# Routing weights of a mixture-of-experts stage: from a matrix product into PSUM to a DMA through DRAM into SBUF

## The chip, the core and the metric

One core of one Trainium2 chip runs the whole program in one launch. The metric is device time in microseconds of one execution; lower is better. The kernel before takes 859.91 us (median of three runs, 859.44 to 859.96).

## The reference, cut to what matters

4096 tokens of width 128 go through four gated blocks, each of which adds to `x`. The change lies in the second block, a mixture of 32 small experts (inner width 64) of which each token takes 8:

```python
scores = sigmoid(h @ gate_w.T)                 # h: layer norm of x
# choose 4 of 8 groups, then 8 of 32 experts; tkw = chosen scores / their sum * 2.5
combine = (one_hot(tki, 32) * tkw[..., None]).sum(1)          # [token, 32]
g = silu(einsum('th,eih->tei', h, w_gate))
u = einsum('th,eih->tei', h, w_up)
routed = einsum('tei,ehi->th', g * u * combine[:, :, None], w_down)
shared = (silu(h @ sh_gate.T) * (h @ sh_up.T)) @ sh_down.T
out = routed + shared
```

All 32 experts are computed for every token; `combine` is zero for those not chosen. The first block is a top-2 mixture over 8 experts, the third an attention of 16 heads in 64 sequences of 64, the fourth an MLP with ternary weights.

## The kernel before

The first block runs alone (lines 1553 to 1638 on TensorE), in 39 tiles of 256 gathered rows; the first pair of the mixture comes after it, at 246 us. The other three blocks run as a pipeline over 8 chunks of 512 tokens: in step `i` of a loop of 11, chunk `B = i` is in the mixture, `C = i-1` at the start of the attention, `D = i-2` at its end and in the first half of the MLP, and `E = i-3` in the MLP's second half. Each engine has this loop written out by hand (from line 1831 on TensorE, 1467 on VectorE, 946 on ScalarE, 728 on GpSimd), with an inner loop of `e = 0..16`: 16 pairs of experts and the shared one, `n = 17*c + e` counting over all chunks. The table `S` at line 440 says at which `e` each piece of the other chunks is put in; what has no place beside a pair (most of the attention's scores, softmax and weighted sum) stands after the loop over `e`, as the chunk's end. Each engine runs its list in order, and semaphores join the lists.

A pair `e` has two experts of width 64 side by side, so that 128 partitions hold the inner dimension and the free dimension holds the 512 tokens:

- TensorE, `gate_up` (line 1661): the gate product into one PSUM bank and the up product into another, three fp16 matmuls of 512 columns each (a value is a high and a low fp16 half).
- ScalarE, `silu` (880): `b_silu`, from the gate's bank.
- VectorE, `pair` (1368): `b_su` = up bank times `b_silu` (line 1374), and then `b_act` = `SPREAD` times `b_su` (line 1378).
- ScalarE, `act_hi` (887), and GpSimd, `low_part` (631): the two fp16 halves `b_ah` and `b_al` of `b_act`.
- TensorE, `down` (1686), three pairs later (`LAG`): 12 matmuls of 128 columns into `ps_out`.

`SPREAD` is the routing weight of each token, laid on the 64 partitions of its expert. TensorE makes it per pair: `spread` (1678) multiplies a constant selector `sel` (built on GpSimd at lines 614 to 620) with `b_cT`, the transposed weights in two fp16 halves, into one PSUM bank:

```python
at_least(pe, b_act_ready, NP * c + e)
w = sel[:, e, :, :].rearrange("p a b -> p (a b)")
pe.matmul(SPREAD, w, b_cT[:, c % 2, :], start=True, stop=True).then_inc(b_spread_ready, 1)
```

There is one such bank, so the matmul waits until VectorE has read the bank for the pair before. TensorE does `gate_up(e)`, `down(e-3)`, `spread(e)` and then that `e`'s pieces of the other chunks. The gate and up products share three banks in turn (`GU`, line 451).

`b_cT` of chunk `B+1` is made during chunk `B`: `route` on TensorE and `score` on ScalarE at `e` = 12, the top-k on VectorE at 12 and 13 (`route_groups`, `route_mask`, `route_top`), the transpose `comb_T` on TensorE at 15, the high half on ScalarE (`comb_hi`, line 873, at 14) and the low half on VectorE (`comb_lo`, 1362, at 14).

SyncE issues all DMAs but the row gathers, which GpSimd issues. In the pipeline its list (lines 557 to 564) holds the loads of context chunks (`load_ctx`, line 548, into `cxC_f`) and the stores of the result (`store`, 553).

Of the kernel before, what the change touches and what calls it, by code (L numbers as in the profile page):

```python
# [33 lines left out]
P = 128  # L34
CT = 512
# [62 lines left out]
def build_flamingo(nc, x_d, ctxT_d, g_xattn_d, g_ffn_d, wg_d, bg_d, w1_d, b1_d, w2_d, b2_d,  # L98
# [12 lines left out]
    LAG = 3  # L111
    V9 = DK + 1

    with ExitStack() as ctx:
# [45 lines left out]
        sel = sb("sel", [P, PAIRS, 2, SEQ], F16)  # L160
# [111 lines left out]
        b_cT = sb("b_cT", [P, 2, CT], F16)  # L272
# [9 lines left out]
        b_ch_ready = sem("b_ch_ready")  # L282
        b_cl_ready = sem("b_cl_ready")
        b_g_ready = sem("b_g_ready")
        b_up_ready = sem("b_up_ready")
        b_spread_ready = sem("b_spread_ready")
# [102 lines left out]
        y_slots = nc.dram_tensor("y_slots", (NTILE * ROWS, P), F32).ap()  # L389

# [34 lines left out]
        N_CONST = 13  # L425
# [7 lines left out]
        def xchunk(c):  # L433
# [11 lines left out]
                 route=12, score=12, groups=12, mask=13, top=13, comb_T=15, comb_hi=14, comb_lo=14, gather=8)  # L445
# [5 lines left out]
        GU, SPREAD = (ps4[:, 2, :], ps4[:, 0, :], ps4[:, 3, :]), ps4[:, 1, :]  # L451
# [11 lines left out]
        def g_bank(n):  # L463

            return GU[2 * (n % NP) % 3]

        def u_bank(n):

            return GU[(2 * (n % NP) + 1) % 3]
# [30 lines left out]
        def _(sp):  # L500
# [55 lines left out]

            load_ctx("C", 0)
            load_ctx("C", 1)
            for i in range(2, NC):
                load_ctx("C", i)  # L560
                store(i - 2)
            for c in (NC - 2, NC - 1):
                store(c)
# [4 lines left out]
        def _(pool):  # L568
            steps = [0]

            def step(ins):
# [28 lines left out]
            step(pool.memset(b_cT[2 * E32:P, :, :], 0.0))  # L600
# [12 lines left out]

            step(pool.memset(sel[:, :, :, :], 0.0))
            step(pool.affine_select(out=sel[:, :, :, :], in_=sel[:, :, :, :], compare_op=ALU.not_equal,
                                    fill=1.0 / WSCALE, base=0, pattern=[[-2, PAIRS], [-1, 2], [0, SEQ]],
                                    channel_multiplier=1))
            pool.affine_select(out=sel[:, :, :, :], in_=sel[:, :, :, :], compare_op=ALU.not_equal,
                               fill=1.0 / WSCALE, base=-E32, pattern=[[-2, PAIRS], [-1, 2], [0, SEQ]],
                               channel_multiplier=1).then_inc(const_ready, 1)  # L620
# [137 lines left out]
        def _(act):  # L758
# [114 lines left out]
            def comb_hi(c):  # L873
                act.wait_ge(b_combT_ready, c + 1)
                at_least(act, b_spread_ready, PAIRS * (c - 1))
                at_least(act, b_cl_ready, c - 1)
                act.activation(b_cT[0:E32, c % 2, :], m("comb_T")[0:E32, :], ACT.Copy, scale=ROUTED_SCALE)\
                   .then_inc(b_ch_ready, 1)
# [65 lines left out]
            comb_hi(0)  # L944

            for i in range(NC + 3):
                B, C, D, E = i, i - 1, i - 2, i - 3
                for e in range(NP):
                    if has(B):
                        if (B, e) != (0, 0):  # L950
                            silu(B, e)
                        if e >= 1:
                            act_hi(B, e - 1)
                    if has(E) and S["gelu_hi"] <= e < S["gelu_hi"] + 2:
                        gelu_hi(E, e - S["gelu_hi"])
                    if has(D):
                        if e == S["probs_T3"]:
                            probs_copy(D, 3)
                        if e == S["o_hi"]:
                            o_hi(D)  # L960
                    if has(C):
                        if e == S["normalise_C"]:
                            normalise(nC, C)
                        if e == S["C_hi"]:
                            norm_hi(nC, C)
                        if e == S["ctx_hi"]:
                            ctx_hi("C", C)
                        if e == S["q_act"]:
                            query(C)
                        if e == S["k_act"]:  # L970
                            key(C)
                    if has(D):
                        if e == S["normalise_D"]:
                            normalise(nD, D)
                        if e == S["D_hi"]:
                            norm_hi(nD, D)
                    if has(B + 1):
                        if S["weigh"] <= e < S["weigh"] + TOP:
                            weigh(B + 1, e - S["weigh"])
                        if e == S["normalise_B"]:  # L980
                            normalise(nB, B + 1)
                        if e == S["B_hi"]:
                            norm_hi(nB, B + 1)
                        if e == S["score"]:
                            score(B + 1)
                        if e == S["comb_hi"]:
                            comb_hi(B + 1)
# [17 lines left out]
        def _(dve):  # L1005
# [356 lines left out]
            def comb_lo(c):  # L1362
                dve.wait_ge(b_ch_ready, c + 1)
                at_least(dve, b_spread_ready, PAIRS * (c - 1))
                STT(out=b_cT[E32:2 * E32, c % 2, :], in0=m("comb_T")[0:E32, :], scalar=ROUTED_SCALE,
                    in1=b_cT[0:E32, c % 2, :], op0=ALU.mult, op1=ALU.subtract).then_inc(b_cl_ready, 1)

            def pair(c, e):
# [4 lines left out]
                if e < PAIRS:  # L1373
                    TT(b_su[:, n % 2, :], u_bank(n), b_silu[:, n % 2, :], ALU.mult).then_inc(b_u_used, 1)  # L1374
                    dve.wait_ge(b_u_used, n + 1)
                    dve.wait_ge(b_spread_ready, PAIRS * c + e + 1)
                    at_least(dve, b_al_ready, n - 1)
                    TT(b_act[:, n % 2, :], SPREAD, b_su[:, n % 2, :], ALU.mult).then_inc(b_act_ready, 1)  # L1378
# [86 lines left out]
            comb_lo(0)  # L1465

            for i in range(NC + 3):
                B, C, D, E = i, i - 1, i - 2, i - 3
                chain.restart()
                for e in range(NP):  # L1470
# [27 lines left out]
                    if has(B + 1):  # L1498
# [11 lines left out]
                        if e == S["comb_lo"]:  # L1510
                            comb_lo(B + 1)
# [13 lines left out]
        def _(pe):  # L1525
# [128 lines left out]
            def comb_T(c):  # L1654
                take(BANK["comb_T"], b_cl_ready, c + 1)
# [69 lines left out]
            def scores(c, p, part):  # L1725
# [12 lines left out]
                elif p == 2:  # L1738
                    if has(c - 1):
                        pe.wait_ge(d_g_ready, FC * (c - 1) + 3)  # L1740
                    elif has(c + 1):
                        pe.wait_ge(b_act_ready, NP * (c + 1) + PAIRS)
# [58 lines left out]
            def d_hidden(c, k):  # L1801
                if k in (0, 3):
                    take(0, d_g_ready, FC * c + k + 1)
                else:
                    pe.wait_ge(c_pT_copied, BP * c + 3)
                    if has(c + 2):
                        pe.wait_ge(b_act_ready, NP * (c + 2) + PAIRS)
# [23 lines left out]
            for i in range(NC + 3):  # L1831
                B, C, D, E = i, i - 1, i - 2, i - 3
                for e in range(NP):
                    if has(C) and e == S["scores0"]:
                        scores(C, 0, 0)
                    if has(B):
# [4 lines left out]
                        if e < PAIRS:  # L1841
                            spread(B, e)
# [110 lines left out]
```

## Time and profile before

| | us |
|---|---|
| median of 3 runs (range) | 859.91 (859.44 to 859.96) |
| the profiled execution's own time | 861.11 |
| its span, first to last instruction | 859.4 |
| TensorE busy (share) | 666.9 (78%) |
| VectorE busy (share) | 606.2 (71%) |
| ScalarE busy (share) | 504.6 (59%) |
| GpSimd busy (share) | 456.6 (53%) |

Durations of instructions come from the one profiled execution. PE is TensorE, PEld its weight loads, DVE is VectorE, ACT ScalarE, POOL GpSimd, SP SyncE; a trailing q is an engine's own queue of instructions, where it issues DMAs. L1378 is line 1378 of the kernel before.
### The profile page before, as it was taken

Reading aid. Unit: us, or ns where it says so; the run is one execution under the profiler, and the core shown is the slowest. Engines: PE = TensorE matmul, PEld = TensorE weight load, DVE = VectorE, ACT = ScalarE, POOL = GpSimd, SP = SyncE. Lnnn points to the kernel's source line nnn. Section 1 sums busy time; section 2 is a strip of 40 time slices with the busy share of each in tenths; the row PEclk is TensorE's granted clock in tenths of the full one; section 3 lists DMA queues with packets and bytes.
Section 4 is the critical chain, followed back from the end, with each engine's and each line's share of the span. In section 5 each row is a group of like instructions: output and inputs, shape, how many; then the busy total and the mean of one; then the engine's idle time right before and its main releaser. Section 6 shows DMA issues by size and latency. Waiting matters only on the chain.

```text
span 859.4 us, 20637 instructions
## 1 busy us (share of the span) xinstructions
PE 666.9 (78%) x7452; PEld 464.0 (54%) x7452; DVE 606.2 (71%) x1362; ACT 504.6 (59%) x913; POOL 456.6 (53%) x445
## 2 busy tenths in 40 slices
PE   6047988996079696897899689789789978998663
PEld 6045777775036354564566366466456645666352
DVE  4994887865167678779769778867976876775540
ACT  2645775663246383674686487387468647565533
POOL 6538875750648385277269339519726723633122
PEclk9999999999569999999899899899989989997675
DMA  9522562362100000000001001000000000000000
GB/s 305 178 60 60 158 179 73 79 73 57 31 19 17 10 14 22 5 14 23 5 2 41 12 1 29 20 5 27 22 5 2 26 1 2 25 3 5 10 13 13
DMA packets 32098, 35.34 MB, mean 41 GB/s; under 512 B 5152, under 2 KB 26144, under 8 KB 31232
## 3 DMA queue, kind: packets, MB, share of 16 engines
q1 hardware_dynamic: 27456, 24.71, 9.4%
q0 software_dynamic: 4544, 9.32, 4.9%
q8 instruction: 63, 1.03, 0.5%
q14 instruction: 35, 0.29, 0.1%
HBM read 24.70 MB, written 9.31 MB: 40 GB/s over the span
## 4 chain that ended last, share of the span: by engine, by line
PE 44%; DVE 27%; issue 9%; POOL 8%; ACT 7%; DMA 3%; SPq 0%; DVEq 0%; ACTq 0%; POOLq 0%
PE ps L1528 7%; PE ps L1529 6%; PE ps L1530 6%; DVE b_act L1378 3%; PE ps L1751 3%; DVE b_su L1374 3%; POOL b_al L636 3%; PE ps L1758 2%; PE ps L1684 2%; POOL stage L685 2%; DVE stage L1237 2%; PE ps_out L1528 2%; ACT w L912 2%; PE ps_misc L1778 2%; PE ps_out L1529 2%
## 5 line engine op out<-in xcount | busy, mean ns | idle before, releaser
L636 POOL TENSOR_TENSOR b_al<-b_act,b_ah 128x512 f16<-128x512 f32 x136 | 157.5, 1161 | 116.1 <-ACT b_ah L891 115.4
L884 ACT ACTIVATE b_silu<-ps 128x512 f32<-128x512 f32 x136 | 80.5, 592 | 68.2 <-PE ps L1530 67.4
L663 POOL DMA_INDIRECT a_rows<-x_rows,slot_token x78 | 94.0, 1205 | 46.7 <-issue 17.6
L1374 DVE TENSOR_TENSOR b_su<-ps,b_silu 128x512 f32<-128x512 f32 x128 | 88.0, 688 | 41.5 <-ACT b_silu L884 25.5
L891 ACT ACTIVATE b_ah<-b_act 128x512 f16<-128x512 f32 x136 | 85.1, 625 | 34.6 <-DVE b_act L1378 32.5
L1528 PE MATMUL ps_out<-wdn,b_ah 128*128 128x128 f16 x544 | 101.9, 224 | 2.8 <-POOL b_al L636 2.3
L1378 DVE TENSOR_TENSOR b_act<-ps,b_su 128x512 f32<-128x512 f32 x128 | 88.5, 692 | 19.0 <-POOL b_al L636 11.6
L1529 PE MATMUL ps_out<-wdn,b_ah 128*128 128x128 f16 x544 | 101.7, 224 | 0.0
L1530 PE MATMUL ps_out<-wdn,b_al 128*128 128x128 f16 x544 | 101.5, 223 | 0.0
L1684 PE MATMUL ps<-b_cT,sel 128*128 128x512 f16 x128 | 50.7, 396 | 53.6 <-DVE b_act L1378 52.1
L685 POOL DMA_INDIRECT stage<-y_slots,idx_u x64 | 61.6, 963 | 35.5 <-DMA y_slots<-a_y 23.5
L843 ACT ACTIVATE a_r<-ps,b1T 128x256 f32<-128x256 f32 x156 | 61.4, 476 | 20.9 <-PE ps L1530 17.1
L625 POOL TENSOR_TENSOR C_rstd<-C_var_eps,half_pow 128x4 f32<-128x4 f32 x8 | 8.3, 1035 | 112.6 <-DVE C_var_eps L1064 112.6
L1528 PEld LDWEIGHTS ps_out<-wdn,b_ah 128*128 128x128 f16 x544 | 54.6, 100 | 21.5 <-issue 6.6
L1529 PEld LDWEIGHTS ps_out<-wdn,b_ah 128*128 128x128 f16 x544 | 54.6, 100 | 15.1 <-issue 2.0
L1528 PE MATMUL ps<-w,stage 128*128 x312 | 55.4, 219 | 6.7 <-DVE stage L1237 5.2
L1528 PE MATMUL ps<-B_hi,wgu_u 128*128 128x512 f16 x136 | 54.4, 400 | 4.9 <-ACT w L917 3.3
L1530 PEld LDWEIGHTS ps_out<-wdn,b_al 128*128 128x128 f16 x544 | 54.6, 100 | 0.0
L1235 DVE CAST stage<-a_r 128x1024 f16<-128x1024 f32 x39 | 28.3, 726 | 37.3 <-ACT a_r L843 37.1
L1417 DVE TENSOR_REDUCE c_max<-ps 128x16 f32<-128x1024 f32 x32 | 39.1, 1222 | 21.9 <-PE ps L1751 21.9
L716 POOL TENSOR_TENSOR w<-w 128x512 f16<-128x512 f32 x32 | 36.3, 1157 | 34.0 <-ACT w L935 33.9
L1529 PE MATMUL ps<-B_lo,wgu_u 128*128 128x512 f16 x136 | 54.3, 399 | 0.0
(309 smaller groups left out, 2029.0 us busy)
## 6 DMA issues: line engine op xcount, KB each, us to landing
y_slots<-a_y SPq DMA_DIRECT2D x39, 128.0 KB, 1.9
stage<-a_w SPq DMA_DIRECT2D x2, 1024.0 KB, 11.2
x_rows<-a_rows SPq DMA_DIRECT2D x8, 256.0 KB, 2.3
cxC_f<-ctxT SPq DMA_DIRECT2D x8, 256.0 KB, 3.0
out<-a_r SPq DMA_DIRECT2D x8, 256.0 KB, 2.4
a_rows<-x_rows,slot_token POOLq DMA_INDIRECT x78
a_r<-ctxT SPq DMA_DIRECT2D x1, 1024.0 KB, 5.4
cbuf<-ctxT SPq DMA_DIRECT2D x1, 1024.0 KB, 9.7
```

The costliest lines, as they stand in the source:

```text
L636: pool.tensor_tensor(b_al[:, n % (LAG + 1), :], b_act[:, n % 2, :], b_ah[:, n % (LAG + 1), :], ALU.subtract).then_inc(b_al_ready, 1)
L663: pool.indirect_dma_start(a_rows[:, k % 4, h, :], None, x_rows, at)\
L685: pool.indirect_dma_start(a_yg[:, k, j, :], None, y_slots, at).then_inc(a_gathered, 16)
L843: act.activation(a_r[:, k % 2, f, :], h_bank(k, f), ACT.Relu, bias=b1T[:, bass.ds(expert * FC + f, 1)], scale=1.0 / WSCALE)\
L884: act.activation(b_silu[:, n % 2, :], g_bank(n), ACT.Silu, scale=1.0 / WSCALE)\
L891: act.activation(b_ah[:, n % (LAG + 1), :], b_act[:, n % 2, :], ACT.Copy).then_inc(b_ah_ready, 1)
L1374: TT(b_su[:, n % 2, :], u_bank(n), b_silu[:, n % 2, :], ALU.mult).then_inc(b_u_used, 1)
L1378: TT(b_act[:, n % 2, :], SPREAD, b_su[:, n % 2, :], ALU.mult).then_inc(b_act_ready, 1)
L1528: pe.matmul(out, w[0], x[0], start=start, stop=False, skip_group_check=shared)
L1529: pe.matmul(out, w[0], x[1], start=False, stop=False, skip_group_check=shared)
L1530: return pe.matmul(out, w[1], x[0], start=False, stop=stop, skip_group_check=shared)
L1684: pe.matmul(SPREAD, w, b_cT[:, c % 2, :], start=True, stop=True).then_inc(b_spread_ready, 1)
```

## The change

The weights of a chunk are stored to DRAM once, in fp32, and SyncE loads them from there for each pair, each expert's row 64 times over, into one of four tiles of 128 x 512 in SBUF (the free half of `stage`). VectorE's second product reads that tile. `spread`, `sel`, `comb_lo` and the low half of `b_cT` go; `comb_hi` becomes `comb_copy`, one fp32 copy that also divides by 64. The bank of `SPREAD` becomes a fourth bank for the gate and up products, whose waits become looser. The two fp16 halves of `b_act` and the down product stay.

```diff
+    RING = 4
-        sel = sb("sel", [P, PAIRS, 2, SEQ], F16)
-        b_cT = sb("b_cT", [P, 2, CT], F16)
+        b_cT = sb("b_cT", [E32, CT], F32)
+        comb_rows = nc.dram_tensor("comb_rows", (2, E32, CT), F32).ap()
+        b_sp = stage[:, 0, :].rearrange("p (n t) -> p n t", n=RING)
-        GU, SPREAD = (ps4[:, 2, :], ps4[:, 0, :], ps4[:, 3, :]), ps4[:, 1, :]
+        GU = ps4[:, 2:4, :], ps4[:, 0:2, :]
...
+            def store_comb(c):
+                sp.wait_ge(b_cT_ready, c + 1)
+                sp.dma_start(comb_rows[c % 2, :, :], b_cT[:, :]).then_inc(comb_stored, 16)
+                sp.wait_ge(comb_stored, 16 * (c + 1))
+
+            def load_spread(c, e):
+
+                q = PAIRS * c + e
+                if q >= RING:
+                    before = q - RING
+                    sp.wait_ge(b_act_ready, NP * (before // PAIRS) + before % PAIRS + 1)
+                src = comb_rows[c % 2, 2 * e:2 * e + 2, :].unsqueeze(1).to_broadcast([2, SEQ, CT])
+                sp.dma_start(b_sp[:, q % RING, :], src).then_inc(b_sp_loaded[q % RING], 16)
+
             load_ctx("C", 0)
-            load_ctx("C", 1)
-            for i in range(2, NC):
-                load_ctx("C", i)
-                store(i - 2)
-            for c in (NC - 2, NC - 1):
-                store(c)
+            store_comb(0)
+            for i in range(NC + 3):
+                B, E = i, i - 3
+                for e in range(PAIRS):
+                    if has(B):
+                        load_spread(B, e)
+                    if e == S["ctx_lo"] + 4 and 1 <= i < NC:
+                        load_ctx("C", i)
+                    if e == S["d_update"] + 4 and has(E):
+                        store(E)
+                if has(B + 1):
+                    store_comb(B + 1)
             sp.wait_ge(stored, 16 * NC)
...
-            def comb_hi(c):
+            def comb_copy(c):
                 act.wait_ge(b_combT_ready, c + 1)
-                at_least(act, b_spread_ready, PAIRS * (c - 1))
-                at_least(act, b_cl_ready, c - 1)
-                act.activation(b_cT[0:E32, c % 2, :], m("comb_T")[0:E32, :], ACT.Copy, scale=ROUTED_SCALE)\
-                   .then_inc(b_ch_ready, 1)
+                at_least(act, comb_stored, 16 * c)
+                act.activation(b_cT[:, :], m("comb_T")[0:E32, :], ACT.Copy, scale=ROUTED_SCALE / WSCALE)\
+                   .then_inc(b_cT_ready, 1)
...
                     dve.wait_ge(b_u_used, n + 1)
-                    dve.wait_ge(b_spread_ready, PAIRS * c + e + 1)
+                    q = PAIRS * c + e
+                    dve.wait_ge(b_sp_loaded[q % RING], 16 * (q // RING + 1))
                     at_least(dve, b_al_ready, n - 1)
-                    TT(b_act[:, n % 2, :], SPREAD, b_su[:, n % 2, :], ALU.mult).then_inc(b_act_ready, 1)
+                    TT(b_act[:, n % 2, :], b_sp[:, q % RING, :], b_su[:, n % 2, :], ALU.mult).then_inc(b_act_ready, 1)
...
             def gate_up(c, e):
+
                 n = NP * c + e
                 x = (nB.hi[:, c % 2, :], nB.lo[:, c % 2, :])
                 if e == 0:
                     pe.wait_ge(nB.hi_ready, c + 1)
                     pe.wait_ge(nB.lo_ready, c + 1)
                     at_least(pe, b_u_used, n)
-                    if c >= 2:
-                        pe.wait_ge(c_pT_copied, BP * (c - 2) + 2)
-                else:
-                    at_least(pe, b_u_used, n - 1)
+                if e < 2 and c >= 2:
+                    pe.wait_ge(c_pT_copied, BP * (c - 2) + 2 + e)
+                if e >= 2:
+                    pe.wait_ge(b_silu_ready, n - 1)
                 split_mm(g_bank(n), wpart(wgu_g, e), x).then_inc(b_g_ready, 1)
-                at_least(pe, b_silu_ready, n)
-                if e == 0 and c >= 2:
-                    pe.wait_ge(c_pT_copied, BP * (c - 2) + 3)
+                if e >= 2:
+                    pe.wait_ge(b_u_used, n - 1)
                 split_mm(u_bank(n), wpart(wgu_u, e), x).then_inc(b_up_ready, 1)
-
-            def spread(c, e):
-
-                if e == 0:
-                    pe.wait_ge(b_cl_ready, c + 1)
-                at_least(pe, b_act_ready, NP * c + e)
-                w = sel[:, e, :, :].rearrange("p a b -> p (a b)")
-                pe.matmul(SPREAD, w, b_cT[:, c % 2, :], start=True, stop=True).then_inc(b_spread_ready, 1)
```

Left out are the removal of the fills of `sel` and `b_cT` on GpSimd, of `comb_lo`, and the waits that name the semaphores that went.

## Rows read from the trace of the kernel before

**Rows 1.** The page: span, and engines' busy time.

```profile
span 859.4 us, 20637 instructions
PE 666.9 (78%) x7452; PEld 464.0 (54%) x7452; DVE 606.2 (71%) x1362; ACT 504.6 (59%) x913; POOL 456.6 (53%) x445
```

**Rows 2.** Busy time of stretches: one chunk's loop over pairs, its end, and 200 to 250 us.

```profile
434.18:485.85 51.67, 43.89 (x471) 28.08 (x471) 44.40 (x120) 31.91 (x65) 38.59 (x37) 0.95 0.08 21
485.85:505.90 20.05, 17.99 (x251) 12.15 (x249) 12.69 (x15) 15.76 (x19) 3.35 (x4) 0.96 0.02 5
...
200.00:250.00 50.00, 17.39 (x151) 10.66 (x149) 17.62 (x65) 12.29 (x29) 19.60 (x21) 0.64 0.15 40
```

**Rows 3.** Groups by line: xcount, then busy us, mean ns, idle before and releasers.

```profile
L1378 DVE TENSOR_TENSOR b_act<-ps,b_su 128x512 f32<-128x512 f32 x128 | 88.5, 692 | 19.0 <-POOL b_al L636 11.6 <-PE ps L1684 3.9 <-DVE b_su L1374 0.2
L1684 PE MATMUL ps<-b_cT,sel 128*128 128x512 f16 x128 | 50.7, 396 | 53.6 <-DVE b_act L1378 52.1 <-DVE b_cT L1365 1.4
L1237 DVE TENSOR_TENSOR stage<-a_r,stage 128x1024 f16<-128x1024 f32 x39 | 47.8, 1226 | 1.3
L1365 DVE SCALAR_TENSOR_TENSOR b_cT<-ps_misc,b_cT 32x512 f16<-32x512 f32 x8 | 5.4, 680 | 10.4 <-ACT b_cT L877 10.4
```

**Rows 4.** Timeline of TensorE: start us, duration us, instruction.

```profile
440.72 0.38 PE L1684 MATMUL ps<-b_cT,sel 128*128 128x512 f16 x1
440.93 0.60 PE L1537 MATMUL ps<-ident,C_xn 128*128 128x128 f32 x4
```

**Rows 5.** Timeline near the start, three engines.

```profile
7.89 1.80 POOL L614 MEMSET sel<- 128x2048 f16 x1
...
14.48 2.30 POOL L646 TENSOR_TENSOR a_rstd<-a_ve,half_pow 128x12 f32<-128x12 f32 x1 [0.18 <-DVE a_ve L1224]
16.84 3.96 DVE L1218 BATCH_NORM_STATS2 B_xn<-x_sb 128x6 f32<-128x128 f32 x20 [2.52 <-DMA x_sb<-x]
```

**Rows 6.** DMA issues: KB each, median us from issue to landing.

```profile
y_slots<-a_y SPq DMA_DIRECT2D x39, 128.0 KB, 1.9
...
cxC_f<-ctxT SPq DMA_DIRECT2D x8, 256.0 KB, 3.0
...
cbuf<-c_wq SPq DMA_DIRECT2D x1, 64.0 KB, 1.9
```

**Rows 7.** DMA of the stretch 369.7 to 374 us, one `cxC_f` load alone.

```profile
DMA packets 144, 0.26 MB, mean 61 GB/s; under 512 B 16, under 2 KB 16, under 8 KB 144
...
q1 hardware_dynamic: 144, 0.26, 17.7%
```

**Rows 8.** DMA of 17 to 25 us, long rows back to back.

```profile
DMA packets 457, 3.35 MB, mean 419 GB/s; under 512 B 48, under 2 KB 48, under 8 KB 48
...
q1 hardware_dynamic: 456, 3.34, 101.0%
```

**Rows 9.** DMA of 26 to 28 us, mostly `b_bc`, one 4 KB row read 128 times.

```profile
DMA packets 260, 0.53 MB, mean 266 GB/s; under 512 B 135, under 2 KB 135, under 8 KB 258
...
q1 hardware_dynamic: 260, 0.53, 68.8%
```

**Rows 10.** One line's copies on ScalarE: count, duration ns min/median/max, first and last start.

```profile
L877 ACT ACTIVATE b_cT<-ps_misc x8: 587/587/588, 244.9 to 695.9; 32x512 f16<-32x512 f32 x8
```

**Rows 11.** Timeline of VectorE: first and last `b_act` of all, then one chunk's last and the next's first.

```profile
246.94 0.69 DVE L1378 TENSOR_TENSOR b_act<-ps,b_su 128x512 f32<-128x512 f32 x1
...
762.21 0.69 DVE L1378 TENSOR_TENSOR b_act<-ps,b_su 128x512 f32<-128x512 f32 x1
...
485.16 0.69 DVE L1378 TENSOR_TENSOR b_act<-ps,b_su 128x512 f32<-128x512 f32 x1
...
505.90 0.69 DVE L1378 TENSOR_TENSOR b_act<-ps,b_su 128x512 f32<-128x512 f32 x1
```

**Rows 12.** A VectorE operation with both inputs in SBUF, and GpSimd at that time.

```profile
L1313 DVE TENSOR_TENSOR b_mx<-b_scb x8: 225/1610/1879, 238.0 to 685.4; 128x64 f32<-128x64 f32 x8
...
471.43 1.61 DVE L1313 TENSOR_TENSOR b_mx<-b_scb 128x64 f32<-128x64 f32 x1
...
471.77 1.18 POOL L636 TENSOR_TENSOR b_al<-b_act,b_ah 128x512 f16<-128x512 f32 x1
```

More of the change, by code:

```diff
@@ L281, in build_flamingo @@
         b_combT_ready = sem("b_combT_ready")
-        b_ch_ready = sem("b_ch_ready")
-        b_cl_ready = sem("b_cl_ready")
+        b_cT_ready = sem("b_cT_ready")
+        comb_stored = sem("comb_stored")
+        b_sp_loaded = [sem(f"b_sp_loaded{n}") for n in range(RING)]
         b_g_ready = sem("b_g_ready")
         b_up_ready = sem("b_up_ready")
-        b_spread_ready = sem("b_spread_ready")
         b_silu_ready = sem("b_silu_ready")
@@ L424, in build_flamingo @@
         STATS = (0, 3), (3, NC)
-        N_CONST = 13
+        N_CONST = 12
         GX0, GF0, GX1, GF1 = 0, 2, 1, 3
@@ L444, in build_flamingo @@
                  D_lo=14, weigh=4, combine=5, norm_B=6, rstd_B=6, normalise_B=8, T_B=10, B_hi=10, B_lo=10,
-                 route=12, score=12, groups=12, mask=13, top=13, comb_T=15, comb_hi=14, comb_lo=14, gather=8)
+                 route=12, score=12, groups=12, mask=13, top=13, comb_T=15, comb_hi=14, gather=8)
         def has(c):
             return 0 <= c < NC
-        GU, SPREAD = (ps4[:, 2, :], ps4[:, 0, :], ps4[:, 3, :]), ps4[:, 1, :]
+        GU = ps4[:, 2:4, :], ps4[:, 0:2, :]
         SC = (ps2, ps4[:, 2:4, :], ps4[:, 0:2, :], ps2)
@@ L463, in g_bank @@
         def g_bank(n):
-            return GU[2 * (n % NP) % 3]
+            return GU[n % NP % 2][:, 0, :]
         def u_bank(n):
-            return GU[(2 * (n % NP) + 1) % 3]
+            return GU[n % NP % 2][:, 1, :]
         def head_pair(n):
@@ L599, in _ @@
             step(pool.memset(b_g4[:, :, :], 3e38))
-            step(pool.memset(b_cT[2 * E32:P, :, :], 0.0))
             step(pool.memset(tri[:, :, :], 1.0))
@@ L612, in _ @@
             pool.tensor_tensor(headmask[:, :], hm[:, 0, :], hm[:, 1, :], ALU.add).then_inc(const_ready, 1)
[L614 to L620, printed above, removed]
             def rstd(n, c):
@@ L943, in _ @@
             silu(0, 0)
-            comb_hi(0)
+            comb_copy(0)
             for i in range(NC + 3):
@@ L986, in _ @@
                         if e == S["comb_hi"]:
-                            comb_hi(B + 1)
+                            comb_copy(B + 1)
                 if has(D):
@@ L1360, in route_top @@
                     .then_inc(b_comb_ready, 1)
[L1362 to L1366, printed above, removed]
             def pair(c, e):
@@ L1464, in _ @@
             route_top(0)
-            comb_lo(0)
             for i in range(NC + 3):
@@ L1509, in _ @@
                             route_top(B + 1)
-                        if e == S["comb_lo"]:
-                            comb_lo(B + 1)
                 if has(C):
@@ L1654, in comb_T @@
             def comb_T(c):
-                take(BANK["comb_T"], b_cl_ready, c + 1)
+                take(BANK["comb_T"], b_cT_ready, c + 1)
                 pe.wait_ge(b_comb_ready, c + 1)
@@ L1740, in scores @@
                         pe.wait_ge(d_g_ready, FC * (c - 1) + 3)
-                    elif has(c + 1):
-                        pe.wait_ge(b_act_ready, NP * (c + 1) + PAIRS)
                 else:
@@ L1806, in d_hidden @@
                     if has(c + 2):
-                        pe.wait_ge(b_act_ready, NP * (c + 2) + PAIRS)
+                        pe.wait_ge(b_u_used, NP * (c + 2) + PAIRS)
                 pe.wait_ge(nD.hi_ready, c + 1)
@@ L1840, in _ @@
                             down(B, e - LAG)
-                        if e < PAIRS:
-                            spread(B, e)
                     if has(D):
```

## The prediction

> **What bounds the kernel now.** I read the page first [rows 1]: in a span of 859.4 us TensorE is busy 78%, VectorE 71%, and no engine is full, so the bound has to be read stage by stage. The change lies wholly in the mixture's 128 pairs, from the first `b_act` at 246.94 us to the end of the last at 762.21 + 0.69 = 762.9 us [rows 11]; what lies before and the 96.5 us after stay as they are. The busy time by stretches then shows one chunk [rows 2]: in the loop over pairs (51.67 us) VectorE and TensorE are busy about 44 us each, and the chunk's end (20.05 us) belongs to TensorE (17.99 us). From one chunk's first `b_act` to the next it is 71.7 us. DMA moves 5 to 21 GB/s there and bounds nothing. The groups by line show where the loop loses [rows 3]: TensorE sits idle for 52.1 us in all before `spread`, because the one bank is read by VectorE's second product of the pair before.
>
> **What is removed.** 128 `spread` matmuls at one step of 440.93 - 440.72 = 0.21 us [rows 4], 27 us of TensorE, and the 52.1 us of idle ahead of them. Not all of that idle would go: `down` still waits for GpSimd's `b_al`, and VectorE's 44.40 us of 51.67 are next in line. Eight `comb_lo` of 0.68 us on VectorE go with 10.4 us of waiting [rows 3]. On GpSimd the fills of `sel` go, from 7.89 us on to just before 14.48 us [rows 5], but there GpSimd next waits for VectorE's variance, and VectorE then for the load of `x` until 16.84 us: nothing.
>
> **What is moved.** `b_act` reads two operands in SBUF instead of one in PSUM. It costs 692 ns now; an operation with both inputs in SBUF takes 1226 ns for 1024 columns [rows 3], so about 0.6 to 0.7 us for 512: nothing. The copy on ScalarE keeps its shape. The gate and up products get a fourth bank, so TensorE can run two pairs ahead instead of one; that helps only if TensorE or its waits set the pace. SyncE's queue gets 8 stores and 128 loads, and a wait in front of each. Behind them, in order, stand the context loads and the stores of results; each comes later by the loads still in flight, some 20 us, and has a chunk of 70 us until it is needed.
>
> **What is added, and sets the sum.** Per chunk a store of 64 KB and 16 loads that each write 256 KB. A 64 KB transfer lands in 1.9 us, a 256 KB load in 3.0 us [rows 6], and such a load alone shows 128 packets of 2 KB and 16 small ones [rows 7]: every one of 16 DMA engines took 8 of 128 rows and closed once. Every transfer of this kernel counts 128 rows in its outermost dimension on both sides. The new loads do so only in SBUF: their source is [2, 64, 512], two rows of DRAM and an inner repeat of 64 with step 0. No transfer of the trace shows how that is dealt out. If engines get whole slices of the outermost dimension, there are two slices, and two engines move 128 KB each, while 14 stand by. The bounds are therefore 3.0 us per load with 16 engines and what two engines need. One engine moves 61 GB/s / 16 / 0.177 = 21.5 GB/s in the load of 2 KB rows [rows 7], 419 / 16 / 1.01 = 25.9 with long rows back to back [rows 8], and 266 / 16 / 0.688 = 24.2 where one row is read 128 times [rows 9], so a repeat alone is not slow. Two engines then take 6.1, 5.05 or 5.4 us for 262,144 bytes. I take two engines, since two equal whole slices are all that the source offers, and 5.5 us: between the repeated row and the 2 KB rows, nearer the first, because here too a row is repeated and the queue never runs empty.
>
> The Trainium skill speaks against the change here: DMA: Bandwidth & Descriptors, section Rules for kernel authors, says that an outermost dimension of fewer than 16 confines the whole DMA to at most that many engines. By that rule the sum below stands, by the `cxC_f` row alone the 810 us of the first rival would; no run here shows it yet.
>
> 16 loads of 5.5 us are 88 us per chunk, more than the 71.7 us that a chunk takes now. So DMA becomes the bound. VectorE's new wait holds all that stands behind `b_act` in its list, the norms, masks and routing of other chunks, and the engines that read `b_act`; they follow at the loads' pace. TensorE's 27 + 52 us are gained where nothing waits for them. **The sum**, against the profiled execution:
>
> - `b_cT` of the first chunk is ready at 244.9 + 0.59 = 245.5 us [rows 10]; its store lands 1.9 us later. A 256 KB load on 16 engines spends about 0.7 of its 3.0 us on data, so 2.3 us are fixed, and the first load lands at 247.4 + 2.3 + 5.5 = 255.2 us.
> - 127 more loads, each behind the one before: 698.5 us.
> - What else these two engines carry: per chunk 8 gathers of 64 KB, a context load and a result of 256 KB, the store of 64 KB; a sixteenth of 1088 KB is 68 KB, at 5.5 us for 128 KB 2.9 us, 23.4 us in 8 chunks.
> - At each of 7 chunk changes the queue runs dry: SyncE issues no load of the next chunk before the store has landed. The store's data goes out behind the last load; its landing (1.9 us less what lay hidden) and the next load's start make about 2 us, 14 us in all.
> - The last load lands at 255.2 + 698.5 + 23.4 + 14 = 991.1 us, and the last `b_act` ends 0.9 us later, at 992.0 instead of 762.9 us: 229.1 us more.
>
> The chunk's end hides below: from a last `b_act` to the next chunk's first it is 505.90 - 485.16 = 20.7 us [rows 11], and the four tiles that may be loaded ahead take 22 us. Its margin is small. The span becomes 859.4 + 229.1 = 1088.5 us, the execution 1.7 us more as now (861.11 against 859.4), and the median was 1.2 us below that execution: **1089 us**.
>
> **Rival 1, sixteen engines.** The loads are dealt out like all others, land in 3.0 us, four ahead, and are hidden below pairs of 3 to 4 us. For it: the 128 rows in SBUF and the row of `cxC_f`. Against it: the source's two. Then 27 us of `spread` go, and I count half of its idle, 26 us, as `down` and VectorE are next; the start costs 1.9 + 3.0 us after 245.5 in place of 246.94, 3.5 us. 859.9 - 27 - 26 + 3.5 = 810 us; all of the idle would give 784. Faster.
>
> **Rival 2, a held second product.** Also with 16 engines: VectorE's `b_mx`, whose inputs both lie in SBUF, takes 0.23 us at best and 1.61 us at the median, and in the chunk shown it ends when GpSimd's `b_al` does [rows 12]. If every `b_act` were so held, for up to 1.16 us, VectorE's loop would grow from 44.40 by 18.6 to 63 us, 11.3 more than the loop takes now, 90 us in 8 chunks: 950 us; held for half as long, 880. It decides from (51.67 - 44.40) / 16 = 0.45 us per pair on, if loads are not the bound. Against it: `b_al` of the pair before mostly ends before the next `b_act` starts. Below a pace of 5.5 us it costs nothing. SBUF — State Buffer of the Trainium skill, section Who interferes with whom, gives the rule that a VectorE operation with two SBUF inputs contends with a GpSimd operation that reads SBUF; the trace agrees in the 1.61 us.
>
> **Rival 3, a slower clock on top.** TensorE will be busy some 62 of 93 us per chunk. Where it was busy 17.39 of 50 us, the granted clock was 0.64 [rows 2], between its two levels of 1.2 and 2.4 GHz. If it fell to 1.2 GHz in the chunk's end, those 18 us of TensorE would no longer fit below the four tiles; at worst 16 us in each of 8 chunks. I count this as the upper part of the forecast's own range.
>
> **How the numbers follow.** Two engines and DMA as the bound: 0.87. Hidden loads: 0.09. The held product, or another cost with hidden loads that ends slower: 0.03. Gains and costs that cancel: 0.01. Inside the forecast, 5.05 us per load gives 1089 - 58 = 1031 and 6.1 gives 1089 + 77 = 1166 us; chunk changes of 0 or 4 us are 14 us either way, and a third of the clock's worst case adds 40. So 1015 to 1205 us, which leaves out the other cases and some of this one's ends, 2 in 10 together. Three runs of this kernel lie within 0.06%, so 0.2% can be told from no change: faster 0.09, same 0.01, slower 0.90.
>
> **What would show it.** Right: each load 2 small closing packets instead of 16; a steady landing every 5.5 us; VectorE waiting before `b_act` for a DMA, 3 to 4 us in most pairs after a chunk's first four, and that wait as the largest of the chain; mean DMA busy near 2 of 16; chunks of about 93 us. Wrong: 16 closing packets, `b_act` without a wait for a DMA, and chunks below 70 us. A forecast right in kind and wrong in size would show in the time between landings and in TensorE's clock.

## The result, and the profile after

The changed kernel takes **1072.06 us** (median of four runs, 1071.56 to 1075.92) against 859.93 for the kernel before in the same comparison: a ratio of 1.2478, 95% interval 1.2448 to 1.2507. The profiled execution took 1072.22 us, its span 1070.4.

The page of the changed kernel: span, busy time, DMA in 40 slices, the queue that SyncE's transfers use, and the chain that ended last.

```profile
span 1070.4 us, 20492 instructions
...
PE 707.5 (66%) x7324; PEld 476.0 (44%) x7324; DVE 599.6 (56%) x1354; ACT 502.5 (47%) x913; POOL 458.7 (43%) x441
...
DMA  9215633411111111111111111111111111110000
...
q1 hardware_dynamic: 44480, 58.79, 16.2%
...
DMA 42%; PE 18%; DVE 15%; issue 10%; POOL 6%; ACT 6%; SPq 3%; ACTq 0%; DVEq 0%; POOLq 0%
```

All engines are less busy in share than in [rows 1]; the DMA row stands at 1 in tenths of 16 engines from the first load to the last, and the chain is 42% DMA. Loads that follow one another for 700 us and show one tenth point to few engines.

One load at work, 601.7 to 607.2 us (with one gather beside it), answers to [rows 7]:

```profile
DMA packets 161, 0.33 MB, mean 59 GB/s; under 512 B 18, under 2 KB 18, under 8 KB 161
...
q1 hardware_dynamic: 129, 0.26, 12.7%
```

12.7% of 16 engines is 2.03 engines. Of the 18 small packets 16 close the gather, so 2 close the load.

Timeline of VectorE, the second product (in brackets: idle before it, and what ended it). The first of all, one chunk's last and the next one's first, three in a row, and the last of all; the answer to [rows 11]:

```profile
256.41 0.69 DVE L1385 TENSOR_TENSOR b_act<-stage,b_su 128x512 f32<-128x512 f32 x1 [10.83 <-DMA stage<-comb_rows]
...
519.70 0.69 DVE L1385 TENSOR_TENSOR b_act<-stage,b_su 128x512 f32<-128x512 f32 x1 [2.63 <-DMA stage<-comb_rows]
539.46 0.69 DVE L1385 TENSOR_TENSOR b_act<-stage,b_su 128x512 f32<-128x512 f32 x1
...
566.25 0.96 DVE L1385 TENSOR_TENSOR b_act<-stage,b_su 128x512 f32<-128x512 f32 x1 [2.58 <-issue]
571.60 0.69 DVE L1385 TENSOR_TENSOR b_act<-stage,b_su 128x512 f32<-128x512 f32 x1 [0.65 <-DVE b_su L1380]
576.93 0.69 DVE L1385 TENSOR_TENSOR b_act<-stage,b_su 128x512 f32<-128x512 f32 x1 [2.61 <-issue]
...
974.54 0.69 DVE L1385 TENSOR_TENSOR b_act<-stage,b_su 128x512 f32<-128x512 f32 x1 [3.04 <-issue]
```

The three in a row stand 5.35 and 5.33 us apart; where gathers run beside the loads it is 5.5 to 5.7 us. From a chunk's last product to the next one's first it is 19.8 us, in [rows 11] 20.7. "Issue" here is a wait whose end the profile cannot assign; from the DMA rows above it is the same load. The groups by line and the waits of VectorE (us, times, longest) sum it up:

```profile
L1385 DVE TENSOR_TENSOR b_act<-stage,b_su 128x512 f32<-128x512 f32 x128 | 106.3, 831 | 273.0 <-issue 212.1
```

```profile
DVE b_act L1385 <- issue: 212.1, 60, 5.2
...
DVE b_act L1385 <- DMA stage<-comb_rows: 46.0, 18, 10.8
```

273 us of idle stand ahead of the second product where [rows 3] had 19.0; and its mean is 831 ns, not 692.

One chunk by stretches, loop and end, columns as in [rows 2]. Here a loop is cut from its first second product's start to its last one's start, so the chunk of the kernel before is given again, cut in the same way, in the first two lines:

```profile
434.18:485.16 50.98, 43.20 (x470) 27.91 (x470) 43.71 (x120) 31.33 (x64) 37.90 (x37) 0.96 0.08 21
485.16:505.90 20.74, 18.68 (x253) 12.32 (x251) 13.38 (x16) 16.34 (x19) 4.04 (x4) 0.94 0.02 6
...
723.20:794.51 71.31, 47.44 (x453) 29.14 (x451) 43.78 (x118) 31.68 (x65) 41.52 (x38) 0.81 0.18 62
794.51:815.03 20.52, 18.42 (x260) 12.57 (x260) 13.29 (x17) 15.74 (x18) 2.31 (x2) 0.93 0.14 49
```

The loop grows from 51.0 us to 71.3 with the same work on VectorE; the end of the chunk takes 20.5 us where it took 20.7, although the granted clock, a mean between the levels of 1.2 and 2.4 GHz, fell in the loop from 0.96 to 0.81 (TensorE busy 43.2 of 51.0 us before, 47.4 of 71.3 now).

### The profile page after: what moved, and what is told of

Same layout as the page of the kernel before. It is cut to its first block, busy times and chain, and to the rows that moved or that the text cites. A ratio compares the mean times of both kernels' runs of the same rounds, so it can differ in the third digit from the quotient of the medians.

```text
span 1070.4 us, 20492 instructions
## 1 busy us (share of the span) xinstructions
PE 707.5 (66%) x7324; PEld 476.0 (44%) x7324; DVE 599.6 (56%) x1354; ACT 502.5 (47%) x913; POOL 458.7 (43%) x441
## 4 chain that ended last, share of the span: by engine, by line
DMA 42%; PE 18%; DVE 15%; issue 10%; POOL 6%; ACT 6%; SPq 3%; ACTq 0%; DVEq 0%; POOLq 0%
DMA stage<-comb_rows 40%; PE ps L1532 2%; PE ps L1745 2%; DVE stage L1249 2%; PE ps L1533 2%; PE ps L1752 2%; POOL b_al L649 2%; PE ps L1534 2%; ACT a_r L856 2%; ACT w L924 2%; DVE stage L1247 1%; POOL stage L698 1%; DVE b_su L1380 1%; SPq L571 1%; DMA x_sb<-x 1%
## 5 line engine op out<-in xcount | busy, mean ns | idle before, releaser
L649 POOL TENSOR_TENSOR b_al<-b_act,b_ah 128x512 f16<-128x512 f32 x136 | 163.7, 1207 | 275.3 <-ACT b_ah L903 275.1
L1385 DVE TENSOR_TENSOR b_act<-stage,b_su 128x512 f32<-128x512 f32 x128 | 106.3, 831 | 273.0 <-issue 212.1
L1532 PE MATMUL ps_out<-wdn,b_ah 128*128 128x128 f16 x544 | 116.7, 243 | 22.5 <-POOL b_al L649 22.0
L1533 PE MATMUL ps_out<-wdn,b_ah 128*128 128x128 f16 x544 | 116.7, 243 | 0.0
L1534 PE MATMUL ps_out<-wdn,b_al 128*128 128x128 f16 x544 | 116.4, 243 | 0.0
L1532 PE MATMUL ps<-B_hi,wgu_u 128*128 128x512 f16 x136 | 61.9, 455 | 82.0 <-DVE b_su L1380 81.9
L1532 PEld LDWEIGHTS ps_out<-wdn,b_ah 128*128 128x128 f16 x544 | 60.3, 111 | 61.2 <-issue 52.2
L1532 PEld LDWEIGHTS ps<-B_hi,wgu_u 128*128 128x128 f16 x136 | 14.8, 109 | 118.4 <-DVE b_su L1380 102.3
L1533 PEld LDWEIGHTS ps_out<-wdn,b_ah 128*128 128x128 f16 x544 | 60.3, 111 | 13.0 <-issue 7.7
L1532 PE MATMUL ps<-B_hi,wgu_g 128*128 128x512 f16 x136 | 61.8, 454 | 0.0
L1533 PE MATMUL ps<-B_lo,wgu_u 128*128 128x512 f16 x136 | 61.6, 453 | 0.0
L1533 PE MATMUL ps<-B_lo,wgu_g 128*128 128x512 f16 x136 | 61.3, 451 | 0.0
L1534 PE MATMUL ps<-B_hi,wgu_u 128*128 128x512 f16 x136 | 61.0, 449 | 0.0
L1534 PE MATMUL ps<-B_hi,wgu_g 128*128 128x512 f16 x136 | 60.4, 444 | 0.0
## 6 DMA issues: line engine op xcount, KB each, us to landing
cxC_f<-ctxT SPq DMA_DIRECT2D x8, 256.0 KB, 10.1
```

The lines of the kernel that those rows point to most:

```text
L649: pool.tensor_tensor(b_al[:, n % (LAG + 1), :], b_act[:, n % 2, :], b_ah[:, n % (LAG + 1), :], ALU.subtract).then_inc(b_al_ready, 1)
L1385: TT(b_act[:, n % 2, :], b_sp[:, q % RING, :], b_su[:, n % 2, :], ALU.mult).then_inc(b_act_ready, 1)
L1532: pe.matmul(out, w[0], x[0], start=start, stop=False, skip_group_check=shared)
L1533: pe.matmul(out, w[0], x[1], start=False, stop=False, skip_group_check=shared)
L1534: return pe.matmul(out, w[1], x[0], start=False, stop=stop, skip_group_check=shared)
```

## The experiments

Theory A: two whole slices put a load on two DMA engines, and bytes over two engines set the pace. Its rivals are B (loads slow for another reason: one row read 64 times, SyncE's order and waits) and, for what would be left with fast loads, H (the second product held beside GpSimd).

### Sixteen engines: two DMAs of one row each

```diff
-                src = comb_rows[c % 2, 2 * e:2 * e + 2, :].unsqueeze(1).to_broadcast([2, SEQ, CT])
-                sp.dma_start(b_sp[:, q % RING, :], src).then_inc(b_sp_loaded[q % RING], 16)
+                for a in range(2):
+                    src = comb_rows[c % 2, 2 * e + a:2 * e + a + 1, :].to_broadcast([SEQ, CT])
+                    sp.dma_start(b_sp[SEQ * a:SEQ * a + SEQ, q % RING, :], src).then_inc(b_sp_loaded[q % RING], 16)
...
-                    dve.wait_ge(b_sp_loaded[q % RING], 16 * (q // RING + 1))
+                    dve.wait_ge(b_sp_loaded[q % RING], 32 * (q // RING + 1))
```

> Each pair's weights are loaded by two DMAs, one per expert: one row of DRAM repeated over 64 partitions, so that the outermost dimension of the source counts 64 and not 2. Bytes read, rows repeated, queue, waits and ring are as in the changed kernel; SyncE issues 32 more DMAs per chunk. Theory A (a load is confined to two DMA engines by its two slices): 16 engines take each DMA, a pair's weights land within 3 to 4 us of their issue and are hidden below pairs of 3 to 4 us; 784 to 830 us. Theory H (A, and with the loads hidden the second product with both inputs in SBUF is held beside GpSimd, as in the first pairs of a chunk of the changed kernel, where it took 1.2 to 1.5 us): mean of the second product above 1.0 us, 835 to 890 us. Theory B (the loads are slow because one row is read 64 times, or through SyncE's order and waits): 1040 us or more.

Measured: 883.04 us, 1.0291 of the kernel before (1.0246 to 1.0336). B falls: the same bytes and repeated rows, the same queue and ring, and 189 us are gone. A holds for the pace. Of the 24.7 us that are left against the kernel before, 5.5 are the later first product (252.40 us against 246.94); for the rest the result lies where H put it. The issues, and the group of the second product:

```profile
stage<-comb_rows SPq DMA_DIRECT2D x256, 128.0 KB, 3.0
```

```profile
L1386 DVE TENSOR_TENSOR b_act<-stage,b_su 128x512 f32<-128x512 f32 x128 | 133.0, 1039 | 28.3 <-POOL b_al L650 17.9
```

The loads land in 3.0 us and hardly anything waits for them, but the product's mean is 1039 ns. The two timelines side by side, VectorE's products and GpSimd's instructions at the same times:

```profile
599.83 1.53 DVE L1386 TENSOR_TENSOR b_act<-stage,b_su 128x512 f32<-128x512 f32 x1 [0.23 <-POOL b_al L650]
...
612.68 0.93 DVE L1386 TENSOR_TENSOR b_act<-stage,b_su 128x512 f32<-128x512 f32 x1
...
623.73 2.06 DVE L1386 TENSOR_TENSOR b_act<-stage,b_su 128x512 f32<-128x512 f32 x1
```

```profile
599.66 2.72 POOL L730 TENSOR_TENSOR w<-w 128x512 f16<-128x512 f32 x2
...
611.45 1.61 POOL L650 TENSOR_TENSOR b_al<-b_act,b_ah 128x512 f16<-128x512 f32 x1
...
624.07 1.17 POOL L650 TENSOR_TENSOR b_al<-b_act,b_ah 128x512 f16<-128x512 f32 x1
```

The product at 612.68 ends at 613.61, 0.55 us after `b_al` (613.06); the one at 623.73 ends at 625.79, again 0.55 us after `b_al` (625.24). All 57 products of the run that take over 0.8 us lie beside a GpSimd operation on 128x512, and each ends 0.55 or 0.56 us after one: 36 after `b_al`, 21 after others, `w` and `cxC_lo` above all. The 25 with nothing beside them take 0.69 us each. The other 46 lie beside small operations, row gathers or a larger operation that starts behind them or is nearly done, and take 0.78 us at most.

### Four slices

```diff
-        comb_rows = nc.dram_tensor("comb_rows", (2, E32, CT), F32).ap()
+        comb_rows = nc.dram_tensor("comb_rows", (2, E32, 2, CT), F32).ap()
...
-                sp.dma_start(comb_rows[c % 2, :, :], b_cT[:, :]).then_inc(comb_stored, 16)
+                sp.dma_start(comb_rows[c % 2, :, :, :], b_cT[:, :].unsqueeze(1).to_broadcast([E32, 2, CT])).then_inc(comb_stored, 16)
...
-                src = comb_rows[c % 2, 2 * e:2 * e + 2, :].unsqueeze(1).to_broadcast([2, SEQ, CT])
+                src = comb_rows[c % 2, 2 * e:2 * e + 2, :, :].rearrange("a r t -> (a r) t")\
+                    .unsqueeze(1).to_broadcast([4, SEQ // 2, CT])
```

> The chunk's weights are stored with each expert's row twice, and a load reads four rows, each repeated 32 times: still one DMA of 256 KB, with an outermost dimension of 4. Theory A: four engines with 64 KB each, 5.34 / 2 = 2.7 us per load, less than a pair of the kernel before takes (51.67 / 16 = 3.2 us): within 2% of the run with two DMAs of one row. Theory B (repeated rows, order and waits): near 1072 us, since reads, order and waits are the same.

Measured: 888.31 us, 0.6% above the run before it: A again. At the start, where the loads still set the pace, the timeline shows it directly:

```profile
259.16 0.69 DVE L1386 TENSOR_TENSOR b_act<-stage,b_su 128x512 f32<-128x512 f32 x1 [2.11 <-issue]
261.84 0.69 DVE L1386 TENSOR_TENSOR b_act<-stage,b_su 128x512 f32<-128x512 f32 x1 [1.38 <-issue]
264.51 0.69 DVE L1386 TENSOR_TENSOR b_act<-stage,b_su 128x512 f32<-128x512 f32 x1 [1.38 <-issue]
```

Steps of 2.68 and 2.67 us: twice the slices, half the time.

### Half the columns, still two slices

```diff
-                src = comb_rows[c % 2, 2 * e:2 * e + 2, :].unsqueeze(1).to_broadcast([2, SEQ, CT])
+                src = comb_rows[c % 2, 2 * e:2 * e + 2, 0:CT // 2].unsqueeze(1).to_broadcast([2, SEQ, CT // 2])
...
-                    TT(b_act[:, n % 2, :], b_sp[:, q % RING, :], b_su[:, n % 2, :], ALU.mult).then_inc(b_act_ready, 1)
+                    TT(b_act[:, n % 2, :].rearrange("p (h t) -> p h t", h=2),
+                       b_sp[:, q % RING, 0:CT // 2].unsqueeze(1).to_broadcast([P, 2, CT // 2]),
+                       b_su[:, n % 2, :].rearrange("p (h t) -> p h t", h=2), ALU.mult).then_inc(b_act_ready, 1)
```

(The load's target is cut to the same 256 columns.)

> A load brings 256 of the 512 columns, still from two slices, and the second product reads them for both halves of the chunk's tokens (the weights of the second half of the tokens are left out). Theory A with bytes as the measure: two engines with 64 KB each, 2.7 us per load, hidden, within 2% of the run with two DMAs of one row. Theory A with the 128 rows as the measure, or theory B by the issue: a load still takes 5.3 us, near 1070 us.

Measured: 892.95 us, 1.1% above the run with 16 engines. Bytes, not rows or issues, are the measure, with a small rest: in the same stretch the steps are 2.94 and 2.95 us, 10% more than half of 5.34.

```profile
258.71 0.69 DVE L1385 TENSOR_TENSOR b_act<-stage,b_su 128x512 f32<-128x512 f32 x1 [1.63 <-issue]
261.65 0.69 DVE L1385 TENSOR_TENSOR b_act<-stage,b_su 128x512 f32<-128x512 f32 x1 [1.65 <-issue]
264.60 0.69 DVE L1385 TENSOR_TENSOR b_act<-stage,b_su 128x512 f32<-128x512 f32 x1 [1.66 <-issue]
```

### No loads

```diff
+                if q < RING:
                     src = comb_rows[c % 2, 2 * e:2 * e + 2, :].unsqueeze(1).to_broadcast([2, SEQ, CT])
                     sp.dma_start(b_sp[:, q % RING, :], src).then_inc(b_sp_loaded[q % RING], 16)
...
-                    dve.wait_ge(b_sp_loaded[q % RING], 16 * (q // RING + 1))
+                    dve.wait_ge(b_sp_loaded[q % RING], 16)
```

> Only the first four pairs of the first chunk are loaded, and every later pair multiplies by one of these four tiles (the routing weights of all other pairs are left out). What remains of the change is the removal of the product on TensorE and of the low half of the weights, and the second product in SBUF. Theory A without a held product: 784 to 815 us. Theory H: 835 to 880 us, mean of the second product above 1.0 us. Whatever two_rows_16_engines needs above this one is the price of DMA traffic that is spread over 16 engines; theory A gives at most 10 us for that.

Measured: 896.45 us, ratio 1.0451 (1.0404 to 1.0497); mean of the second product 1035 ns. The direction is H's, the size is outside its range: I had overlooked that the four loads that remain still come from two slices. The first chunk's last product starts at 308.58 us here and at 293.96 with 16 engines, 14.6 us later, which is more than the whole difference of 13.4 us. In the middle a chunk takes 605.30 to 680.22, 74.9 us, against 592.29 to 667.70, 75.4 us, with all loads on 16 engines; over the last five steps from chunk to chunk the difference is 0.5 to 1.2 us. The loads on 16 engines, with the waits for them, cost about that much there.

### The second product from PSUM again, weights in SBUF

```diff
-                    TT(b_su[:, n % 2, :], u_bank(n), b_silu[:, n % 2, :], ALU.mult).then_inc(b_u_used, 1)
+                    TT(u_bank(n), u_bank(n), b_silu[:, n % 2, :], ALU.mult).then_inc(b_u_used, 1)
...
-                    TT(b_act[:, n % 2, :], b_sp[:, q % RING, :], b_su[:, n % 2, :], ALU.mult).then_inc(b_act_ready, 1)
+                    TT(b_act[:, n % 2, :], b_sp[:, q % RING, :], u_bank(n), ALU.mult).then_inc(b_act_ready, 1)
...
-                    pe.wait_ge(b_u_used, n - 1)
+                    pe.wait_ge(b_act_ready, n - 1)
```

(TensorE's three other waits on `b_u_used` change in the same way.)

> As two_rows_16_engines, but the first product is written back into its own PSUM bank, and the second product reads it there: one of its inputs lies in PSUM again, the weights stay in SBUF. TensorE gets the bank back one product later. Theory H (the second product is held beside GpSimd because both of its inputs lie in SBUF): its mean falls from 1039 ns to 690 to 750 ns, and the time falls by at least half of the (1.039 - 0.692) x 128 = 44 us of VectorE that were held, to 861 us or less; 800 to 860. If the 44 us are held for another reason (DMA writing SBUF, or the reading of the weights' tile itself): the mean stays above 1.0 us, and the time at 875 us or more.

Measured: 855.10 us, median of ten runs; ratio to the kernel before 0.9967 (0.9949 to 0.9985). It is the one version with all of the routing weights that beats both kernels; against the kernel before it gains 0.3%. The second product, by its line (ns min/median/max):

```profile
L1386 DVE TENSOR_TENSOR b_act<-stage,ps x128: 686/687/690, 250.9 to 756.0; 128x512 f32<-128x512 f32 x128
```

Not one of 128 is held, with the same loads writing SBUF and the same `b_al` on GpSimd (its mean falls from 1233 to 1160 ns). 28 us of the 44 us come back as time. No run takes the GpSimd operations away; that they are the other side of the hold rests on the traces, in which every held product ends at the same distance behind one.

### The kernel before, one operand from SBUF

```diff
+            step(pool.memset(b_flat[:, :], 0.25 / WSCALE))
...
-                    TT(b_act[:, n % 2, :], SPREAD, b_su[:, n % 2, :], ALU.mult).then_inc(b_act_ready, 1)
+                    TT(b_act[:, n % 2, :], b_flat[:, :], b_su[:, n % 2, :], ALU.mult).then_inc(b_act_ready, 1)
```

> The kernel before, with one operand of the second product replaced: not the PSUM bank but a constant tile of SBUF, filled once at the start (the routing weights are left out; the product on TensorE that makes them and its waits stay). No DMA is added. Theory H: mean of the second product 0.95 to 1.1 us in place of 692 ns, and the time 880 to 920 us: VectorE's loop of 44.40 us in 51.67 grows by some 5.6 us, and TensorE still waits for the second product. If the hold comes from the loads or from the tile being freshly written: 692 ns and 860 us.

Measured: 884.88 us, ratio 1.0308 (1.0277 to 1.0339), with the product at

```profile
L1380 DVE TENSOR_TENSOR b_act<-b_flat,b_su 128x512 f32<-128x512 f32 x128 | 135.2, 1057 | 18.0 <-POOL b_al L638 11.6 <-PE ps L1686 2.7 <-DVE b_su L1376 0.2
```

H without any load: this part of the change alone costs 26 us.

### The kernel before, one product on TensorE per chunk

```diff
             def spread(c, e):
 
+                if e > 0:
+                    return
...
-                    dve.wait_ge(b_spread_ready, PAIRS * c + e + 1)
+                    dve.wait_ge(b_spread_ready, c + 1)
```

> The kernel before, with the product on TensorE made for the first pair of each chunk alone and its bank kept for all 16 pairs (the routing weights of the other 15 pairs are left out). The second product still reads PSUM, and no DMA is added: what the removal on TensorE is worth by itself. Theory A, as the first rival of the prediction sums it (27 us of matmuls and half to all of 52 us of idle): 784 to 815 us. Theory V (VectorE is next, and the chunk shrinks only to what it needs): the chunk of two_rows_16_engines, 75.4 us, less 5.6 us of held products is 69.8 us, 1.9 us per chunk less than before: 840 to 850 us.

Measured: 849.98 us, ratio 0.9899 (0.9869 to 0.9930). Theory A falls. The time lies at the upper end of V's range, but not by V's sum, which took 1.9 us off every chunk. One chunk's loop and end:

```profile
573.09:622.81 49.72, 40.41 (x453) 26.12 (x453) 43.73 (x120) 31.23 (x64) 38.61 (x38) 0.94 0.08 21
622.81:644.73 21.92, 19.86 (x255) 12.80 (x253) 13.38 (x16) 16.23 (x19) 3.23 (x3) 0.91 0.02 5
```

49.72 + 21.92 is 71.6 us, in the kernel before 71.7: what the loop gains, the end gives back. The gain comes from the first three chunks (the fourth starts 182.1 us after the first product, before 187.2) and the last two. TensorE's waits show where most of the 52.1 us went:

```profile
PE ps L1528 <- DVE b_su L1374: 23.3, 14, 3.2
...
PE ps_misc L1658 <- DVE b_comb L1359: 19.6, 8, 4.2
```

It now waits for VectorE a step later, at the gate and up products (no such wait in the kernel before) and at the transpose of the weights (4.2 us before). What holds the middle chunks at 71.6 us was not separated; a granted clock of 0.94 and 0.91 in place of 0.96 and 0.94 is part of the rows, not shown to be the cause.

### A ring of two

```diff
-    RING = 4
+    RING = 2
```

> The changed kernel with two tiles for the loads in place of four: nothing else differs. Theory A (bytes over two engines set the pace; the ring only covers the chunk's end): steps of 5.3 us in the loop as before, and at each of 7 chunk changes two loads less are ready, so that the fifth product, which came 11.6 us after the first, comes some 6.8 us later: 1072 + 48 = 1120 us, 1095 to 1140. If the pace came from the latency of a load and the number in flight: steps of 8 us and more, above 1400 us. If the chunk's end were not covered by the preloaded tiles at all: 1072 us.

Measured: 1121.1 us (one run), where theory A's sum gave 1120. Timeline after a chunk change:

```profile
744.76 0.69 DVE L1385 TENSOR_TENSOR b_act<-stage,b_su 128x512 f32<-128x512 f32 x1
747.62 0.69 DVE L1385 TENSOR_TENSOR b_act<-stage,b_su 128x512 f32<-128x512 f32 x1
753.03 1.47 DVE L1385 TENSOR_TENSOR b_act<-stage,b_su 128x512 f32<-128x512 f32 x1 [3.14 <-DMA stage<-comb_rows]
758.37 0.79 DVE L1385 TENSOR_TENSOR b_act<-stage,b_su 128x512 f32<-128x512 f32 x1 [3.27 <-issue]
763.86 0.69 DVE L1385 TENSOR_TENSOR b_act<-stage,b_su 128x512 f32<-128x512 f32 x1 [2.24 <-issue]
```

Two products run at the engines' pace, and from there on a step is 5.34 to 5.49 us: half the loads in flight, the same pace. The fifth comes 19.1 us after the first; in the changed kernel it is 11.6 us. The sum was right in its total and not in its terms: in place of 6.8 us at each of seven chunk changes, the chunk behind the first change takes no longer, and those behind the other six take 6.6 to 9.4 us longer.

### Two engines, second product from PSUM

The edit of product_from_psum, on the changed kernel.

> The changed kernel with the loads as they are (two slices), and the second product reading the first one from PSUM as in product_from_psum. Theory A (the loads' pace of 5.34 us hides what the second product loses): its mean falls from 831 ns to 690 to 700, and the time stays within 1% of 1072 us, 1061 to 1075, although 16 engines made the same edit worth 28 us. If the held products count in full below the loads too: 1072 - 18 = 1054 us or less.

Measured: 1074.39 us (four runs, 1071.7 to 1078.5), with a mean of the product of 687 ns and a span of the profiled execution of 1070.4 us, the span of the changed kernel. Below a pace of 5.34 us the held products cost nothing.

## Why the prediction held, and where it did not

**Two engines: shown.** Two closing packets, 2.03 engines busy, 5.34 us per load with two slices and 2.67 with four, 3.0 us to the landing with 64. The Trainium skill, DMA: Bandwidth & Descriptors, section Rules for kernel authors, confines a DMA to at most as many engines as its outermost dimension counts, if that is below 16; the trace agrees, with 2.03 engines at two, and the runs do with half the time per load at four.

**The size of the load term: off by 20 us.** 5.5 us were taken between two rows; 5.34 came, 24.5 GB/s per engine, near the 24.2 of the repeated row. 127 loads are 678.2 us in place of 698.5. The rest of the way from the first product to the last is 974.54 - 256.41 - 678.2 = 39.9 us, against 23.4 + 14 in the sum; how it divides between other traffic and chunk changes was not measured, but the store, which the sum let land in 1.9 us, took 3.9 at the median. The first load came near the sum (product at 256.41, landing forecast at 255.2), the time after the last product was 95.2 us instead of 96.5. The last product ended at 975.2 and not at 992.0, and that is the miss of the time.

**The cover of the chunk's end: shown** by the ring of two, where the fifth product of a chunk comes 7.5 us later and the whole takes 49 us more. **The later context loads: harmless**, though late: they land 10.1 us after their issue (16.7 at most) in place of 3.0, and by the profile no reader of their tile waits for them. **The clock, rival 3:** it fell to 0.81 in the loop and was 0.93 in the end, which took no longer (20.52 us against 20.74); in that chunk nothing was paid for it.

**The second product "about 0.6 to 0.7 us for 512: nothing": wrong as a price.** It measured 831 ns in the changed kernel and 1039 with fast loads; 30 and 57 of 128 took over 0.8 us. In the time of the changed kernel it is nothing, but only because the loads' pace covers it (1074.39 us without any held product). The nearest row was the wrong one: the 1226 ns came from the first block, while `b_mx` of [rows 12], with both inputs in SBUF beside `b_al`, stood in the same loop. Rival 2 had its mechanism right, though 21 of the 57 were held beside other GpSimd operations than `b_al`. That its 880 to 950 us holds the 883 measured is in part luck: the mean hold was 0.35 us (1039 - 692 ns), and by its own sum a hold decides only from 0.45 us per pair on. VectorE's mean slack did not take the holds up; 28 us of 44 came as time. The Trainium skill's SBUF — State Buffer, section Who interferes with whom, says that a VectorE operation with two SBUF inputs contends with a GpSimd operation that reads SBUF; the runs agree: with fast loads 57 products of 128 were held, and none with one input in PSUM.

**Rival 1's 810 us: wrong.** It credited all 27 us of matmuls and half of the 52.1 us of idle. Without a load and without a held product, leaving out 15 of 16 `spread` products gave 8.6 us (858.55 to 849.98, 1.0%), and the whole change with hidden loads and no held product 0.3%. TensorE's idle ahead of `spread` was mostly slack that other waits took over: two of them grew by 38.7 us. So the chances of the two rivals stood the wrong way round: with hidden loads the change as written is slower, by 2.9%, not faster.

## What to carry to other kernels

Count the outermost dimension of both sides of a DMA before counting its bytes: a broadcast that leads with 2 runs on two engines, and two DMAs of one row each bring 16. An operand moved from PSUM to SBUF can cost VectorE more (here 44 us) than the product it saves TensorE (27 us), if GpSimd works beside it; writing the intermediate back to PSUM keeps one input there. And idle time ahead of an instruction is worth what the chunk's period gives when that instruction is taken out, which one run with the instruction left out tells.

## What the hardware showed that was not expected

SyncE itself is held by such loads. Its issue instructions (ns min/median/max), in the changed kernel and in the one with 16 engines:

```profile
L571 SPq DMA_DIRECT2D stage<-comb_rows x128: 484/3956/7327, 248.4 to 954.7; - x128
```

```profile
L572 SPq DMA_DIRECT2D stage<-comb_rows x256: 444/596/1668, 248.5 to 776.3; - x128
```

With two engines an issue takes 3.96 us at the median, with 16 it takes 0.60, so that everything in SyncE's list moves at the loads' pace.

A second product that starts first can still be the one that waits: with 16 engines the one at 623.73 starts 0.34 us before `b_al` at 624.07 and ends 0.55 us after it. Nine of the 57 are like it, 0.20 to 0.34 us ahead, though starts on GpSimd are rough in the profile. The Trainium skill's SBUF — State Buffer, section SBUF: two separate sides, gives the port to whichever starts first, for its whole instruction; by these starts the order in the nine is the other one. The hold also goes the other way: 13 products that start 0.10 to 0.30 us ahead of `b_al` take 0.69 us as if alone, and there `b_al` takes 1.41 to 1.61 us, where its median is 1.16.
